# Two 42-column remainders of w1 in one group of eight matmuls

## The edit

The last pair (k = 21) has only 42 real columns in each half. Now the gate columns lie in columns 0 to 41 and the a columns in columns 64 to 105 of the first half of its slice, and one group of eight matmuls computes both into one bank. GELU reads partitions 0 to 63 of that bank and writes partitions 64 to 127 of its tile; the gated product works on partitions 64 to 127 alone. The rows of w2 and the biases move along, and the unused partitions 0 to 63 of the last ffn tile are set to zero once. The slices read from memory keep their size, and the matmuls of w2 keep their number.

```diff
--- before.py
+++ after.py
@@ -20,6 +20,7 @@
 DH = 64
 HID = 2730
 PAIRS = 22
+LAST = (PAIRS - 1) * 128
 NTC = 8
 NSTEP = 2 * NW
 BF = ml_dtypes.bfloat16
@@ -77,12 +78,15 @@
     w1p = np.zeros((2, D, 2, PAIRS * 128), np.float32)
     w1p[:, :, 0, 0:HID] = w1[:, :, HID:]
     w1p[:, :, 1, 0:HID] = w1[:, :, 0:HID]
+    w1p[:, :, 0, LAST + 64:HID + 64] = w1[:, :, LAST:HID]
+    w1p[:, :, 1, LAST:] = 0.0
     p["w1"] = np.ascontiguousarray(
         w1p.reshape(2, 8, 128, 2, PAIRS, 128).transpose(0, 4, 2, 1, 3, 5)
         .reshape(2, PAIRS, 128, 2048))
     w2 = np.asarray(inputs["L0_ffn_w2"], np.float32)
     w2p = np.zeros((2, PAIRS * 128, D), np.float32)
-    w2p[:, 0:HID] = w2
+    w2p[:, 0:LAST] = w2[:, 0:LAST]
+    w2p[:, LAST + 64:HID + 64] = w2[:, LAST:]
     p["w2"] = np.ascontiguousarray(
         w2p.reshape(2, PAIRS, 128, 8, 128).transpose(0, 3, 2, 1, 4)
         .reshape(2, 8, 128, PAIRS * 128))
@@ -96,6 +100,8 @@
     b1p = np.zeros((2, 2, PAIRS * 128), np.float32)
     b1p[:, 0, 0:HID] = b1[:, HID:]
     b1p[:, 1, 0:HID] = b1[:, 0:HID]
+    b1p[:, 0, LAST + 64:HID + 64] = b1[:, HID + LAST:]
+    b1p[:, 1, LAST + 64:HID + 64] = b1[:, LAST:HID]
     b1c = b1p.reshape(2, 2, PAIRS, 128).transpose(3, 0, 1, 2).reshape(128, 2 * 2 * PAIRS)
     p["cols"] = np.ascontiguousarray(np.concatenate(
         [cols(inputs["L0_ffn_ln_g"]).reshape(128, 16), cols(inputs["L0_ffn_ln_b"]).reshape(128, 16),
@@ -576,6 +582,9 @@
                 mm = pe.matmul(out=PS[:, 2 * (k % 2) + ga, :],
                                lhsT=w1sl[K % 4][:, kc, ga * 128:(ga + 1) * 128],
                                rhs=h2n[:, kc, :], start=(j == 0), stop=(j == 7))
+            if k == PAIRS - 1:
+                mm.then_inc(pe_w1, 2)
+                break
             mm.then_inc(pe_w1, 1)
 
     def pe_unit(pe, n, u):
@@ -843,8 +852,12 @@
         act.wait_ge(pe_w1, 2 * K + 1)
         if K >= 2:
             act.wait_ge(v_ff, K - 1)
-        act.activation(out=gel[k % 2][:], in_=PS[:, 2 * (k % 2), :], func=AF.Gelu,
-                       bias=b1_c(s // NW, 0, k)).then_inc(a_ge, 1)
+        if k < PAIRS - 1:
+            act.activation(out=gel[k % 2][:], in_=PS[:, 2 * (k % 2), :], func=AF.Gelu,
+                           bias=b1_c(s // NW, 0, k)).then_inc(a_ge, 1)
+        else:
+            act.activation(out=gel[k % 2][64:128, :], in_=PS[0:64, 2 * (k % 2), :], func=AF.Gelu,
+                           bias=b1_c(s // NW, 0, k)[0:64, :]).then_inc(a_ge, 1)
 
     def act_chunk(act, n, j):
         p, ci = divmod(j, nch(n))
@@ -999,9 +1012,17 @@
             dve.wait_ge(a_ge, K + 1)
             if k == 0 and s:
                 dve.wait_ge(pe_w2, s * 8)
-            dve.scalar_tensor_tensor(out=ffn[:, k, :], in0=PS[:, 2 * (k % 2) + 1, :],
-                                     scalar=b1_c(s // NW, 1, k), in1=gel[k % 2][:],
-                                     op0=ALU.add, op1=ALU.mult).then_inc(v_ff, 1)
+            if k < PAIRS - 1:
+                dve.scalar_tensor_tensor(out=ffn[:, k, :], in0=PS[:, 2 * (k % 2) + 1, :],
+                                         scalar=b1_c(s // NW, 1, k), in1=gel[k % 2][:],
+                                         op0=ALU.add, op1=ALU.mult).then_inc(v_ff, 1)
+            else:
+                if s == 0:
+                    dve.memset(ffn[0:64, k, :], 0.0)
+                dve.scalar_tensor_tensor(out=ffn[64:128, k, :], in0=PS[64:128, 2 * (k % 2), :],
+                                         scalar=b1_c(s // NW, 1, k)[64:128, :],
+                                         in1=gel[k % 2][64:128, :],
+                                         op0=ALU.add, op1=ALU.mult).then_inc(v_ff, 1)
         if n >= NSTEP:
             return
         if k in UNIT_AT and UNIT_AT[k] < 8:
```

## The program it belongs to

```python
xn = layernorm(x)                     # x: (8, 4096, 1024)
y = xn
for l in range(2):                    # the part that the change touches
    y = y + local_attention(shift_token(y) @ wqkv[l]) @ wo[l]    # windows of 512
    h = layernorm(shift_token(y)) * lg[l] + lb[l]
    h = h @ w1[l] + b1[l]             # w1: (1024, 2 * 2730)
    a, g = jnp.split(h, 2, axis=-1)
    y = y + (a * gelu(g)) @ w2[l] + b2[l]                        # w2: (2730, 1024)
out = x + banded_attention(xn) * silu(y)
```

## The kernel as it stood

| | |
|---|---|
| time before, median of 3 | 3754.98 us |
| lowest and highest | 3748.62 and 4045.43 us |
| profiled execution, its time | 3745.77 us |
| its span on the slowest core (core 6) | 3744.2 us |
| TensorE busy with matmuls, core 6 | 3152.1 us (84%) |
| VectorE busy | 1542.5 us (41%) |
| ScalarE busy | 1522.3 us (41%) |
| GpSimd busy | 562.9 us (15%) |
| mean granted TensorE clock, core 6 | 0.958 |

### Profiler output for the unedited kernel

One profiled execution on the slowest core, in us unless ns is written; L12 is line 12 of the kernel. 1 busy time (PEld: TensorE's weight loads), 2 busy tenths in 40 slices (PEclk: granted clock), 3 DMA queues, 4 the chain that ended last, 5 costly groups with the idle time before them and its releaser, 6 DMA issues.

```text
span 3744.2 us, 47312 instructions; the slowest of 8 cores (3693.2 to 3744.2 us)
## 1 busy us (share of the span) xinstructions
PE 3152.1 (84%) x15447; PEld 1415.8 (38%) x15754; DVE 1542.5 (41%) x2300; ACT 1522.3 (41%) x2149; POOL 562.9 (15%) x590
## 2 busy tenths in 40 slices
PE   0025798979797979898999999999999997999996
PEld 0012343434343434343444444343434343444443
DVE  1054434343334333434343534344343433125556
ACT  1054343434343434344434344434353443136556
POOL 1002303020212121212130303031211210000000
PEclk9976899989899999999999999999999999999998
DMA  9965436363535464533333333333424244312222
GB/s 142 116 151 163 113 107 147 112 148 123 132 131 129 138 131 140 135 136 112 133 127 110 127 132 107 134 107 119 140 97 143 100 138 157 131 68 100 91 91 96
DMA packets 105677, 463.56 MB, mean 124 GB/s; under 512 B 11424, under 2 KB 19744, under 8 KB 96032
## 3 DMA queue, kind: packets, MB, share of 16 engines
q1 hardware_dynamic: 102912, 410.77, 32.5%
q0 software_dynamic: 2528, 49.75, 10.6%
HBM read 484.59 MB, written 72.35 MB: 149 GB/s over the span
## 4 chain that ended last, share of the span: by engine, by line
PE 67%; DMA 9%; DVE 8%; ACT 6%; issue 6%; another core or an unknown queue 3%; SPq 1%; DVEq 0%; ACTq 0%
PE ps L576 30%; PE ps L595 8%; PE ps L657 7%; PE ps L761 6%; DMA w1sl<-w1s 5%; PE ps L640 4%; DMA p1x<-x 3%; PE ps L670 3%; DVE efd L1085 3%; PE ps L764 2%; PE ps L621 2%; DVE o_asm L1066 1%; ACT pT L859 1%; PE ps L681 1%
## 5 line engine op out<-in xcount | busy, mean ns | idle before, releaser
L576 PE MATMUL ps<-h2n,w1sl 128*128 128x512 bf16 x5517 | 1275.4, 384 | 152.7 <-DMA w1sl<-w1s 92.1
L576 PEld LDWEIGHTS ps<-h2n,w1sl 128*128 128x128 bf16 x5632 | 549.8, 99 | 807.2 <-issue 193.0
L657 PE MATMUL ps<-ffn,w2sl 128*128 128x512 bf16 x2730 | 657.6, 381 | 16.6 <-DMA w2sl<-w2s 8.2
L1002 DVE SCALAR_TENSOR_TENSOR ffn<-ps,c_cols,gel 128x512 bf16<-128x512 f32 x352 | 264.2, 750 | 863.9 <-PE ps L576 714.4
L846 ACT ACTIVATE gel<-ps,c_cols 128x512 bf16<-128x512 f32 x352 | 241.9, 687 | 606.6 <-PE ps L576 606.1
L657 PEld LDWEIGHTS ps<-ffn,w2sl 128*128 128x128 bf16 x2816 | 261.6, 98 | 328.1 <-issue 58.8
L859 ACT ACTIVATE pT<-ps,negm 128x1024 bf16<-128x1024 f32 (+3 forms) x312 | 325.3, 1077 | 120.5 <-PE ps L621 120.3
L556 POOL TENSOR_TENSOR efp<-yh,rs 128x512 f32<-128x512 bf16 x48 | 76.4, 1591 | 1628.3 <-DVE nb L1186 1628.3
L540 POOL TENSOR_TENSOR t<-qc,tab 128x512 f32<-128x512 bf16 x128 | 162.8, 1272 | 661.1 <-ACT qc L823 368.6
L691 PE MATMUL ps<-ident,p1xn 128*128 128x128 bf16 x256 | 32.1, 305 | 266.6 <-ACT p1xn L919 263.7
L761 PE MATMUL ps<-xnT,W 128*128 128x512 bf16 x998 | 228.5, 379 | 2.6 <-DVE yh L1074 1.2
(11 more groups left out here) (115 smaller groups left out, 3016.2 us busy)
## 6 DMA issues: line engine op xcount, KB each, us to landing
w1sl<-w1s SPq DMA_DIRECT2D x352, 512.0 KB, 3.6
w2sl<-w2s SPq DMA_DIRECT2D x128, 704.0 KB, 4.3
W<-wqks SPq DMA_DIRECT2D x48, 1024.0 KB, 7.7
w1s<-w POOLq DMA_DIRECT2D x10, 2048.0 KB, 53.2
p1x<-x SPq DMA_DIRECT2D x32, 512.0 KB, 6.2
x<-x SPq DMA_DIRECT2D x32, 512.0 KB, 3.5
out<-x SPq DMA_DIRECT2D x32, 512.0 KB, 2.6
w2s<-w POOLq DMA_DIRECT2D x4, 2816.0 KB, 108.3
```

The costliest lines, as they stand in the source:

```text
L576: mm = pe.matmul(out=PS[:, 2 * (k % 2) + ga, :], lhsT=w1sl[K % 4][:, kc, ga * 128:(ga + 1) * 128], rhs=h2n[:, kc, :], start=(j == 0), stop ...
L657: mm = pe.matmul(out=PS[:, c % 2, :], lhsT=w2sl[C % 2][:, fk, :], rhs=ffn[:, fk, :], start=(fk == 0), stop=(fk == PAIRS - 1))
L1002: dve.scalar_tensor_tensor(out=ffn[:, k, :], in0=PS[:, 2 * (k % 2) + 1, :], scalar=b1_c(s // NW, 1, k), in1=gel[k % 2][:], op0=ALU.add, op ...
```

## Forecast, written ahead of the run

TensorE was taken to set the pace at the last w1 slot; 15 steps x 1.35 us plus 1.73 us in the last step make 22 us less, so 3733 us, range 3718 to 3751 us.

## Measured

The kernel now needs 0.77% less time.

| | before | after |
|---|---|---|
| median of 20 runs | 3755.89 us | 3716.63 us |
| profiled execution: time, span of its slowest core | 3745.77, 3744.2 us (core 6) | 3710.8, 3709.3 us (core 2) |
| matmul busy time on that core | 3152.1 us | 3113.4 us |

The ratio of after to before is 0.9923 with a 95% interval of 0.9899 to 0.9946. On 3755.89 us that is 28.9 us less (20 to 38). In some executions of either kernel the records show a lower clock on some or all cores and a time some per cent longer; the ratio leaves these out, the medians (39 us apart) do not.

What follows compares the result with a forecast made beforehand.

Steps and rivals of the forecast that it cites:

- A group of eight is worth 1.73 us of the path: Last slot of the w1 pairs, each of 16 steps: one group of eight matmuls less, 27.6 us of TensorE time.
- 0.38 us of it comes back each step: Before the first Exp: GELU still starts at 2013.44, so Exp comes 1.35 us earlier, not 1.73; TensorE's wait grows 0.38 us.
- Half the partitions with the same row length take the same time: GELU and product of the last pair: halves have the same row length, so they were given the same durations.
- The sum, 22 us: Whole kernel: 15 steps x 1.35 us, and 1.73 us in the last step, where no scores follow, are 22 us.
- After it, both engines run as before, 1.35 us earlier: Behind the first Exp of a step: TensorE and ScalarE keep their former course, only shifted 1.35 us earlier.
- The way to end slower: Third score group: longer pause costs TensorE its pace, 1.93 us in each of 15 steps, 29 us; time 3762 us.

## Looking back

### Why the prediction held, and which term it lacked

The main cause of the outcome is the TensorE time of 128 matmuls, one group of eight in each of 16 steps. With eight matmuls put back in each step behind the group that now computes both remainders (the joint group), and everything else of the change kept, the kernel took 1.0012 times the kernel before (0.9982 to 1.0041), where the change took 0.9923 (0.9899 to 0.9946). A smaller second part, which the forecast lacked, came from the TensorE clock.

- *A group of eight is worth 1.73 us of the path.* It held. The stretch of the w1 pairs in an undisturbed step (from its first matmul of w1 to its first score matmul) fell from 100.15 to 98.42 us. Sixteen matmuls in 3.45 us are 215.6 ns each. The Trainium skill, "TensorE: Matmul & The Clock Gate", section "Wait — 56ns, not 53.3ns?", gives 215.7 ns from start to start for 512 columns at 2.4 GHz; the trace agrees.
- *0.38 us of it comes back each step, because the last GELU stands bare ahead of the table load and the first Exp.* It held: the first Exp moved from 1.83 to 2.21 us behind the first scores, and TensorE's wait for it grew from 0.43 to 0.82 us. With the joint group one slot earlier (slot 20 of 0 to 21), so that the last GELU runs beside a group again, both numbers were back at 1.83 and 0.43. The load takes 1.28 us in every trace. "ScalarE activation tables: per-element evaluation and per-set limits" of the Trainium skill, section "What a function is on this engine", has 1283 ns between two functions of different sets; the trace agrees.
- *Half the partitions with the same row length take the same time.* It held: GELU 0.680 us for 64 rows against 0.687 for 128, the product 0.756 against 0.751. The one memset took 0.485 us.
- *The sum, 22 us.* The measured 28.9 us (20 to 38) holds it, and it is probably short by one term. (By the ratio the time is 3727 us, inside the stated 3718 to 3751 us; the plain median, 3716.63 us, lies 1.4 us below.) The step of the forecast that did not hold is "After it, both engines run as before, 1.35 us earlier". An attention stretch runs from a step's first score matmul to the next step's first matmul of w1. Stretches 1 to 7 all have the same pause of TensorE of about 2.3 us; behind it the granted clock fell to half in 6.9 of 7 before and in 1.0 of 7 after. Stretches 1 to 8 together should have grown by 8 x 0.38 = 3.0 us and shrank by 6.9 us; 9.9 us over 5.9 falls is 1.7 us for each. Within one kernel, stretches 9 to 15 with a fall were on average 1.3 us (before) and 1.5 us (after) longer than those without, so the falls make up most of the 9.9 us. In stretches 9 to 15 the falls stayed about the same (3.0 and 2.5 of 7), and the time grew by 2.9 us, where 7 x 0.38 make 2.7.
- *The way to end slower was that a longer wait at the third score group costs TensorE its pace.* It did not: behind the wait of 0.82 us four matmuls took 1.04 us, as behind 0.43. The pace was lost, and won back, at another pause that the forecast did not look at. That the sum came close is partly luck: this second part makes about a third of the measured gain, and the forecast had no term for it.

Whether the clock falls hangs on the moment of the pause and not on how busy TensorE is. With 0, 8 and 16 matmuls behind the joint group there were 1.0, 5.9 and 0.5 falls of 7. With 16, TensorE had 27.6 us more work than before the change, and the time was 12.8 us above it (ratio 1.0034, 0.9990 to 1.0078). Counted from the clock's last rise in the same step, 96 of 97 pauses with a fall began between 112.42 and 114.01 us, and all 135 without one began before or after that. The change moved the pause from 113.1 to 111.9 us (medians), out of that range. On the clock's own timing the Trainium skill, "TensorE: Matmul & The Clock Gate", section "What's actually happening", says that what judges the activity runs freely and is not tied to the kernel's start; no run here shows that part itself. So the falls are a gain that came with this shift of 1.35 us; another shift can take it away again, as the eight matmuls put back did.

What stays open: the first seven stretches of w1 pairs gave 17.2 us where 12.1 were due. There TensorE waits for slices of w1 while the weights of the second layer are converted (the waits for these slices are 92.1 us before and 90.6 after on the slowest cores), and the cores of one execution differ by more than is in question: 741.8 to 790.4 us after. In the kernels of the experiments these stretches missed what was due as well, by up to 16 us (757.2 against 773.1 us with the joint group one slot earlier, 785.6 against 797.3 with sixteen matmuls put back). Nothing was run on it. The interval of the whole, 20 to 38 us, would also hold a gain without the falls; they are shown in the profiles, not in the times.

### What to carry to other kernels

Where an engine that sets the pace loses a group at the end of a stage, look at what used to run beside that group: here 0.38 of 1.73 us per step came back because an activation and a table load had lost their cover, and putting the short tile one slot earlier covers them again. Put a dummy of the removed work back to see whether the removed work, and not the rest of the edit, carries the gain; put back more than was removed to part the work from a shift in time. And compare the granted clock of like stretches before crediting a difference to the work: a shift of one or two microseconds can change how often a pause ends in a clock fall.

### What the runs showed of the hardware that was not expected

A pause of TensorE of about 2.3 us, in the same place of seven like stretches, ended in a fall of the granted clock to 0.5 in almost every one of them in one kernel (6.9 of 7) and in few in two others (1.0 and 0.5), with less work in one and with more in the other; where the pause began, counted from the clock's last rise, parted the two. A fall made 16 matmuls behind the pause take 3.17 instead of 2.33 us and cost 1.3 to 1.7 us in all (1.5 from the kernels with 8 and with 16 matmuls put back: 601.5 - 593.3 us over 5.4 falls).
